# Replacing the down projection's operands one inner pair at a time in a fused attention and MLP kernel

### What is the reference?

```python
def _L0_ffn_ref(x, ...):
    def _dequant(qweight, scales, qzeros, g_idx):
        w = (qw[:, None, :] >> shifts[None, :, None] & 15).reshape(-1, qweight.shape[1])
        z = ((qz[:, :, None] >> shifts[None, None, :] & 15) + 1).reshape(qzeros.shape[0], -1)
        return (w - z[g_idx]) * scales[g_idx]
    h = _silu(xf @ Wg) * (xf @ Wu)      # Wg, Wu: 1024 x 2752
    out = h @ Wd                        # Wd: 2752 x 1024
x = _layernorm(x + attention(x))        # x: 2048 x 1024
x = _layernorm(x + ffn(x))
```

### What does the change do?

The down units' two halves are dealt with apart. `halves` makes two of the four differences before any store of the unit has landed, writing one into a buffer of its own (`d_diff`), and issues three stores; then come `sums_last`, the block sum of the running column, and only then `sums` with the other two differences and the last store. The layout in memory becomes four arrays by operand (`wa`, `wb`, `wx`, `wc`). Units are dealt to columns in groups of six to five columns, two in the first. The last chunk's first three blocks of token rows are requested ahead of the chunk's loads of x. In the down products the window of inner pairs slides: three pairs for each token pair in the first three visits, two in the last, and an operand's pair is replaced by its successor at the last step that uses it. VectorE adds the last product of a corner from PSUM straight into `e_y`, and GpSimd adds the partial sum to `e_y` before that. The last two token tiles are finished in another order, and the last tile is normalised and stored in two halves, by VectorE and ScalarE.

```diff
-    def combine(self, pool, u):
+    def halves(self, pool, u):
...
+            pool.wait_ge(self.zeroed, 1)
+        pool.tensor_tensor(out=self.diff[:, :], in0=a[:, BANK:HID], in1=a[:, 0:BANK], op=ALU.subtract
+                           ).then_inc(self.combined, 1)
+        pool.dma_start(self.d["wb"][i], b[:, :]).then_inc(self.stored[u % 3], 16)
+        pool.wait_ge(self.combined, 4 * i + 1)
+        pool.tensor_tensor(out=a[:, BANK:HID], in0=b[:, BANK:HID], in1=a[:, BANK:HID], op=ALU.subtract
+                           ).then_inc(self.combined, 1)
+        pool.dma_start(self.d["wx"][i], self.diff[:, :]).then_inc(self.diff_out, 16)
+        pool.wait_ge(self.combined, 4 * i + 2)
+        pool.dma_start(self.d["wa"][i], a[:, :]).then_inc(self.stored[(u - 1) % 3], 16)
+    def sums(self, pool, u):
+        b, i = self.val[u % 3], (u - UNITS_IN) // 2
+        pool.wait_ge(self.stored[u % 3], self.store_count(u) - 16)
+        pool.tensor_tensor(out=b[:, BANK:HID], in0=b[:, BANK:HID], in1=self.diff[:, :], op=ALU.subtract
+                           ).then_inc(self.combined, 1)
+        pool.wait_ge(self.combined, 4 * i + 3)
+        pool.tensor_tensor(out=b[:, 0:BANK], in0=b[:, 0:BANK], in1=b[:, BANK:HID], op=ALU.subtract
+                           ).then_inc(self.combined, 1)
+        pool.wait_ge(self.combined, 4 * i + 4)
+        pool.dma_start(self.d["wc"][i], b[:, :]).then_inc(self.stored[u % 3], 16)
...
+            if c == CHUNKS - 1:
+                self.dq.all_stored(sp, UNITS_EARLY)
+                gu.load_tokens(sp, 0)
+                for s in range(2):
+                    sp.wait_ge(self.xe_out[s], 32 * TT // 2)
+                gu.load_tokens(sp, 1)
+                gu.load_tokens(sp, 2)
             for t in range(TT):
...
+def window(j):
+    visit, tp = divmod(j, TOKEN_PAIRS)
+    first = DEEP * tp // TOKEN_PAIRS + DEEP * visit
+    return range(first, first + DEEP - (visit == VISITS - 1))
+RUNS = window(PAIRS - 1).stop
...
-FIRST_SPLIT = {"B11": 292, "T2": 294, "T1": 296, "B21": 299, "T3": 300, "T4": 301, "B22": 302}
+    return len(window(jj - FIRST_PAIR)) if jj >= FIRST_PAIR else QUAD
+def weight_loads(jj):
+    return sum(len(parts(i - FIRST_PAIR)) if i >= FIRST_PAIR else 1 for i in range(jj % 2, jj + 1, 2))
+FIRST_SPLIT = {"B11": 298, "T2": 299, "T1": 300, "B21": 301, "T3": 302, "T4": 303, "B22": 304}
...
+SPLITS = sorted([(at, 0, name) for name, at in FIRST_SPLIT.items()] +
+                [(position(USED_BY[name], HALVES, last_step(r - DEEP)) + 4, r, name)
+                 for r in range(DEEP, RUNS) for name in USED_BY])
...
+        first, s, runs = r % INNER, r % DEEP, 1 if r else DEEP
+        sp.dma_start(self.td[name].bitcast(F32)[:, 1, s:s + runs, :],
+                     self.d[src][first:first + runs, :, bass.ts(col, BANK)].rearrange("i p c -> p i c")
+                     ).then_inc(self.td_in[name], 16)
...
-        return range(UNITS_IN + (j - 1) * SLOTS // 18, UNITS_IN + j * SLOTS // 18) if 1 <= j <= 18 else range(0)
+        group, i = divmod(j - 1, 5)
+        first = UNITS_IN + 6 * group + (i + 1 if i else 0)
+        return range(first, min(first + (1 if i else 2), UNITS)) if 1 <= j <= 18 else range(0)
...
-            if last and j == TILES - 2:
+            if last and j == TILES - 1:
+                self.load_third(sp, 0, "T1")
                 self.dq.all_stored(sp, UNITS)
+                sp.wait_ge(self.dq.diff_out, 16 * INNER)
                 self.load_third(sp, 0, "B11")
                 self.load_third(sp, 0, "T2")
-            if last and j == TILES - 1:
-                self.load_third(sp, 0, "T1")
             self.load_weights(sp, jj + 2)
             if last and j == TILES - 1:
...
+        def operands(step, names):
+            for r in range(DEEP, RUNS):
+                if last_step(r - DEEP) == step:
+                    for name in names:
+                        self.load_third(sp, r, name)
         for j in range(PAIRS):
-            g, tp, _ = of_pair(FIRST_PAIR + j)
-            last, after = tp == TOKEN_PAIRS - 1 and g < len(SETS) - 1, tp == 0 and g > 0
-            if after:
-                for name in ("T4", "B22"):
-                    self.load_third(sp, g, name)
-            if last:
-                for name in ("B11", "T2", "T1", "B21"):
-                    self.load_third(sp, g + 1, name)
+            visit, tp = divmod(j, TOKEN_PAIRS)
+            operands(j, ("B11", "T2"))
+            operands(j - 1, ("T4", "B22"))
+            operands(j, ("T1", "B21"))
             if j + 2 < PAIRS:
                 self.load_weights(sp, FIRST_PAIR + j + 2)
-            if last:
-                self.load_third(sp, g + 1, "T3")
-            if g == 0 and 1 <= tp + 1 < TOKEN_PAIRS and tp + 1 > 1:
+            operands(j, ("T3",))
...
-            for u in self.units(h, j - 2):
+            units = self.units(h, j - 2)
+            for u in units:
                 self.dq.finish(pool, u, u + 1)
+            self.sums_last(pool, jj)
+            for u in units:
                 if u >= UNITS_IN and u % 2:
-                    self.dq.combine(pool, u)
-            self.sums_last(pool, jj)
+                    self.dq.sums(pool, u)
...
+            if corner == "21":
+                pool.wait_ge(self.p1s_done, jj + 1)
+                if visit:
+                    pool.wait_ge(self.c21_done, full(jj - TOKEN_PAIRS))
+                n, y, e = 3 * j, self.y[2 * tp + 1][:, 0:BANK], self.p1s[s]
+            elif corner == "12":
+                pool.wait_ge(self.u2_done, full(jj))
+                if visit:
+                    pool.wait_ge(self.c12_done, jj - TOKEN_PAIRS + 1)
+                n, y, e = 3 * j + 1, self.y[2 * tp][:, BANK:HID], self.u2[s]
             else:
-                pool.wait_ge(self.c12_done, jj + 1)
-                y, e = self.y[2 * tp][:, BANK:HID], self.u2[s]
-            pool.wait_ge(self.y_sum, 3 * j if corner == "22" else 3 * j + 1 + (corner == "12"))
+                pool.wait_ge(self.u3_done, full(jj))
+                if visit:
+                    pool.wait_ge(self.c22_done, full(jj - TOKEN_PAIRS))
+                n, y, e = 3 * j + 2, self.y[2 * tp + 1][:, BANK:HID], self.u3[s]
+            pool.wait_ge(self.y_sum, n)
...
             if j + 1 < PAIRS:
                 self.sums_first(pool, jj + 1)
-            if j:
-                add(jj - 1, "21")
-                add(jj - 1, "12")
             add(jj, "22")
             if j + 1 < PAIRS:
                 self.sums_last(pool, jj + 1)
-            if g == len(SETS) - 1 and tp:
+                add(jj + 1, "21")
+                add(jj + 1, "12")
+            if visit == VISITS - 1 and tp:
                 rstd(2 * tp - 2)
                 rstd(2 * tp - 1)
-        add(FIRST_PAIR + PAIRS - 1, "21")
-        add(FIRST_PAIR + PAIRS - 1, "12")
-        rstd(NKEY - 2)
-        rstd(NKEY - 1)
+        rstd(LAST_ROWS[2])
+        rstd(LAST_ROWS[3])
...
+        def last_corner(jj):
+            tp = of_pair(jj)[1]
+            y = self.y[2 * tp + 1][:, BANK:HID]
+            dve.wait_ge(self.y_sum, 3 * (jj - FIRST_PAIR) + 3)
+            dve.tensor_tensor(y, ps[:, 3 * (jj % 2) + 2, :], y, ALU.add).then_inc(self.c22_done, 1)
+        def last_rows(t):
+            jj = FIRST_PAIR + PAIRS - 1
+            dve.wait_ge(self.c12_done, jj + 1)
+            step.mark(dve.bn_stats(self.stats[:, t, 1, :], self.y[t][:, BANK:HID]))
+            step.wait()
+            mv, rstd = self.mv[:, t, :], self.rstd[:, t:t + 1]
+            dve.bn_aggr(mv, self.stats[:, t, :, :].rearrange("p h s -> p (h s)")).then_inc(self.var_done, 1)
+            dve.wait_ge(self.rstd_done, row_order(t))
+            dve.tensor_scalar(self.y[t][:, BANK:HID], self.y[t][:, BANK:HID], mv[:, 0:1], rstd, ALU.subtract, ALU.mult
+                              ).then_inc(self.last_normed[1], 1)
...
-                dve.tensor_tensor(self.p1s[s][:, :], self.p1s[s][:, :], b, ALU.add).then_inc(self.c21_done, 1)
+                y = self.y[2 * of_pair(jj)[1] + 1][:, 0:BANK]
+                dve.wait_ge(self.y_sum, 3 * j3 + 1)
+                dve.tensor_tensor(y, b, y, ALU.add).then_inc(self.c21_done, 1)
             elif third and name == "P3":
-                dve.wait_ge(self.u2_done, full(jj))
-                dve.tensor_tensor(self.u2[s][:, :], self.u2[s][:, :], c, ALU.add).then_inc(self.c12_done, 1)
+                y = self.y[2 * of_pair(jj)[1]][:, BANK:HID]
+                dve.wait_ge(self.y_sum, 3 * j3 + 2)
+                dve.tensor_tensor(y, c, y, ALU.add).then_inc(self.c12_done, 1)
```

More of the change, by code:

```diff
@@ L171, in store @@
         eng.wait_ge(self.scaled, u + 1)
[L172 to L177, removed]
         w = int(name == "up")
@@ L204, in store_count @@
     @staticmethod
     def store_count(u):
-        return 16 * len([v for v in range(u % 3, u + 1, 3)]) + 16 * len([v for v in range(u % 3, u + 1, 3) if v >= UNITS_IN])
+        return 16 * sum(1 + (v >= UNITS_IN and v % 2) for v in range(u % 3, u + 1, 3))
```

(110 more changed lines are left out.)

115 lines of the change are left out of this document (55 added, 60 removed).

### Where does the old version spend its time?

The page is one execution under the profiler, slowest core; times in us unless marked ns, Lnnn a source line. Parts: engine busy times, 40 slices in busy tenths (PEclk is TensorE's granted clock), DMA queues, the critical chain, the costliest instruction groups (busy, mean ns, idle before and its releaser), DMA issues.

```text
span 1802.8 us, 21891 instructions
## 1 busy us (share of the span) xinstructions
PE 1690.4 (94%) x7680; PEld 1388.2 (77%) x7680; DVE 1284.6 (71%) x1677; ACT 599.9 (33%) x990; POOL 942.7 (52%) x887
## 2 busy tenths in 40 slices
PE   8999899968999999999999998998989899999995
PEld 7888677756888888878888776877768688787774
DVE  7567777845878876644777676868768776877865
ACT  4223233323533333223433232322243423423433
POOL 5232534762456463451246666566637465655675
PEclk9999999998999999999999998998999999999998
DMA  6666463674445554443544545545364512414232
GB/s 217 216 211 230 137 224 126 245 278 152 162 134 193 192 173 157 158 153 135 187 134 167 183 173 177 206 157 199 146 210 171 202 54 88 140 53 167 84 123 94
DMA packets 109677, 297.93 MB, mean 165 GB/s; under 512 B 10517, under 2 KB 34289, under 8 KB 103168
## 3 DMA queue, kind: packets, MB, share of 16 engines
q1 hardware_dynamic: 82048, 194.93, 30.9%
q0 software_dynamic: 27088, 98.45, 16.5%
q10 hardware_dynamic: 432, 3.15, 0.5%
HBM read 198.37 MB, written 98.38 MB: 165 GB/s over the span
## 4 chain that ended last, share of the span: by engine, by line
PE 54%; POOL 13%; DVE 11%; DMA 11%; issue 8%; ACT 2%; SPq 0%; DVEq 0%; POOLq 0%; ACTq 0%
PE ps L90 18%; PE ps L91 17%; PE ps L92 17%; DMA wd<-d_val 4%; POOL e_y L1450 2%; DVE c_s L1235 2%; POOL c_sf L1246 1%; DMA d_sz<-table_up,idx_in 1%; POOL c_sf L1250 1%; PE ps L1283 1%; DVE d_val L158 1%; DVE b_stats L542 1%; DVE b_neg_max L786 1%; POOL c_sf L1269 1%; DVE d_q L144 1%
## 5 line engine op out<-in xcount | busy, mean ns | idle before, releaser
L1235 DVE TENSOR_TENSOR c_s<-c_sf,c_s 128x512 fp32r<-128x512 f32 (+2 forms) x296 | 228.4, 772 | 138.6 <-ACT c_s L1229 134.4
L1229 ACT ACTIVATE c_s<-c_sf 128x512 fp32r<-128x512 f32 (+2 forms) x296 | 169.0, 571 | 395.1 <-PE ps L92 304.8
L90 PE MATMUL ps<-c_T,c_s 128*128 128x512 f32 x680 | 271.7, 400 | 29.2 <-DVE c_s L1235 29.2
L91 PE MATMUL ps<-c_T,c_s 128*128 128x512 f32 x680 | 269.5, 396 | 0.0
L92 PE MATMUL ps<-c_T,c_s 128*128 128x512 f32 x680 | 268.9, 395 | 0.0
L90 PE MATMUL ps<-c_B,c_s 128*128 128x512 f32 x528 | 207.7, 393 | 0.2 <-DVE c_s L1235 0.2
L91 PE MATMUL ps<-c_B,c_s 128*128 128x512 f32 x528 | 206.4, 391 | 0.0
L92 PE MATMUL ps<-c_B,c_s 128*128 128x512 f32 x528 | 206.4, 391 | 0.0
L90 PEld LDWEIGHTS ps<-c_T,c_s 128*128 128x128 f32 x680 | 130.3, 192 | 60.1 <-DVE c_s L1235 32.6
L1235 DVE TENSOR_TENSOR c_s<-c_wf,c_s 128x512 fp32r<-128x512 f32 x130 | 127.7, 982 | 56.8 <-ACT c_s L1229 55.8
L1450 POOL TENSOR_TENSOR e_y<-e_y,c_u 128x512 f32<-128x512 f32 x64 | 90.6, 1416 | 127.8 <-DVE c_u L1613 118.3
(11 more groups left out here) (184 smaller groups left out, 3844.5 us busy)
## 6 DMA issues: line engine op xcount, KB each, us to landing
c_wf<-w_in SPq DMA_DIRECT2D x42, 1024.0 KB, 7.4
hs<-c_h SPq DMA_DIRECT2D x88, 256.0 KB, 2.9
w_in<-d_val POOLq DMA_DIRECT2D x48, 448.0 KB, 6.7
c_hf<-hs SPq DMA_DIRECT2D x24, 768.0 KB, 4.8
wd<-d_val POOLq DMA_DIRECT2D x22, 512.0 KB, 6.9
wt<-d_val POOLq DMA_DIRECT2D x22, 512.0 KB, 3.8
e_T<-wt SPq DMA_DIRECT2D x12, 768.0 KB, 6.0
a_x_f<-xT SPq DMA_DIRECT2D x32, 256.0 KB, 6.7
```

The costliest lines, as they stand in the source:

```text
L90: pe.matmul(out, lhs[0], rhs[0], start=first, stop=False, skip_group_check=chained)
L91: pe.matmul(out, lhs[0], rhs[1], start=False, stop=False, skip_group_check=chained)
L1229: act.activation(self.s_hl[b % 4][:, 0, 0:depth(jj), :], src, ACT.Copy).then_inc(self.shi_done, 1)
L1235: dve.tensor_tensor(self.s_hl[b % 4][:, 1, 0:k, :], src, self.s_hl[b % 4][:, 0, 0:k, :].bitcast(F32), ALU.subtract).then_inc(self.slo_done, 1)
```

### How long did it take before?

| what | us |
|---|---|
| TensorE busy, of the span 1802.8 | 1690.4 (94%) |
| VectorE busy | 1284.6 (71%) |
| GpSimd busy | 942.7 (52%) |
| ScalarE busy | 599.9 (33%) |
| TensorE's wait for the token rows `c_xs`, one time, up to 411.3 us | 16.0 |
| TensorE's waits for VectorE's low part `c_s`, from 985 to 1340 us | 26.3 in 6, longest 7.6 |
| the same from 1340 to 1770 us | 10.7 in 7, longest 5.1 |
| TensorE's waits for VectorE's `c_u`, from 1340 to 1770 us | 8.0 in 12, longest 1.0 |
| GpSimd's idle time before `combine`'s first difference (L193), until a store of `d_val` landed | 65.1 in 10 |
| VectorE's idle time before centring a unit (L158), until a store of `d_val` landed | 28.0 in 3 |

### What did the forecast say?

The prediction took TensorE to bound the kernel and counted its waits and slow stretches. Its terms, -32 - 9 - 7 - 6 + 6 = -48 us, gave 1753 us, range 1735 to 1776.

### What happened to the run time?

The kernel now needs 1.0% less time.

The changed kernel takes 1783.97 us (median of four runs, 1780.54 to 1785.22) against 1801.57 us: ratio 0.9896, 95% interval 0.9878 to 0.9914, 17.6 us faster. The forecast was 1753 us with a range from 1735 to 1776 us. The profiled execution of after was its fastest (span 1778.5 us) and that of before its slowest (1802.8), so the two traces differ by 24.3 us; what follows splits those 24.3.

What follows compares the result with a forecast made beforehand.

Steps and rivals of the forecast that it cites:

- The down units' stage: Down units, 985 to 1320 us: block sum no longer stands behind GpSimd's waits for stores; 32 us of about 40 lost.
- the earlier token rows: Token rows at 411 us: request goes out at about 393.5 us, so TensorE's 16.0 us wait shrinks by 9.
- The end: After the last matmul: no GpSimd additions and only half-width steps, 7 us less.
- the last visit's price: Last visit of down products: two pairs give TensorE 9.5 us a step, VectorE and GpSimd about 10 each; 6 us given back.
- The splits: Down products: operand splits no longer come in bursts, which held TensorE some 10.7 us; 6 us taken.
- its slow case: Last visit's steps 15 us or more, clock drops, later first loads stall down products, dequantizing stalls move: about 1815 us; slower 0.04.

### Why the prediction missed: the last visit

Of the 48 us forecast 24.3 came between the two traces.

**The down units' stage: right, and undersized.** The forecast took 32 us from the block sum that stood behind waits for stores, and 9 from the earlier token rows, 41 in all; 49.2 were gained before the first down matmul. The token rows gave 9.8 (TensorE resumes at 401.56 us instead of 411.34, after a wait of 9.7 us instead of 16.0), so the rest gave 39.4. TensorE's waits for `c_s`, 26.3 us from 985 to 1340 us before, are gone up to the first down matmul, and the clock stayed at 1.00 over the whole stretch from 440 to 1286 us, where it had been 0.95 from 985 to 1320. The forecast had worked out a loss of 40 us there and took 32 of it. GpSimd's wait for a store of the unit did not vanish; it fell from 70.4 us in 11 to the 19.9 us of this row (its second two differences, idle time and times), and now stands behind the block sum instead of ahead of it. The units are also dealt to the columns in another way, and no run tells the two apart:

```profile
  DMA wb<-d_val: 19.9, 6
```

**The end: right.** 7 us were forecast, 5.5 came. The two last additions on GpSimd are gone from the end, and the last tile is normalised in halves of 0.81 and 0.55 us side by side where one of 1.24 us stood:

```profile
1770.73 0.81 ACT L1606 ACTIVATE e_y<-e_y,e_neg_mean,e_rstd 128x512 f32<-128x512 f32 x1 [0.88 <-POOL e_neg_mean L565]
1770.74 0.55 DVE L1661 TENSOR_SCALAR e_y<-e_y,e_mv,e_rstd 128x512 f32<-128x512 f32 x1 [1.57 <-POOL e_neg_mean L565]
```

**The failing step: the last visit's price.** The forecast saw that the last visit would have 9.5 us of matmuls a step beside about 10 us of work on VectorE and on GpSimd, and gave back 6 us for it. The loss of the visit's last 7 steps over their matmuls rose from 7 to 34 us, by 28. This is the main cause of the small gain. The error was to take the sum of an engine's work as the length of the step. VectorE was busy 79.3 us in those 7 steps (11.3 a step) and GpSimd 64.2 (9.2), and a step took 14.5. VectorE's sum was itself too low in the forecast: its list left out the operand splits, which the sliding window puts into this visit too (9 in the 7 steps, 7.2 us). But even 11.3 us a step would have been only 13 us over the matmuls. The two engines work in their programs' order and wait for each other in turn. One step of the changed kernel's timeline (start, duration, engine, line, operation, tiles, idle before and its releaser):

```profile
1716.22 0.74 POOL L1305 TENSOR_TENSOR c_sf<-c_hf 128x256 f32<-128x256 f32 x1
1717.03 0.73 POOL L1309 TENSOR_TENSOR c_sf<-c_sf,c_hf 128x256 f32<-128x256 f32 x1
...
1718.36 0.43 DVE L1294 TENSOR_TENSOR c_s<-c_sf,c_s 128x256 fp32r<-128x256 f32 x1 [4.01 <-ACT c_s L1288]
...
1720.08 1.28 DVE L552 BATCH_NORM_STATS2 e_stats<-e_y 128x6 f32<-128x512 f32 x2
...
1722.24 1.41 POOL L1525 TENSOR_TENSOR e_y<-e_y,c_u 128x512 f32<-128x512 f32 x1 [3.80 <-DVE c_u L1679]
1722.30 0.47 PE L90 MATMUL ps<-e_T,c_s 128*128 128x512 f32 x1 [1.80 <-DVE c_u L1679]
...
1726.63 1.41 POOL L1525 TENSOR_TENSOR e_y<-e_y,c_u 128x512 f32<-128x512 f32 x1 [0.87 <-DVE c_u L1675]
...
1730.33 0.58 POOL L563 TENSOR_TENSOR e_rstd<-e_var_eps,minus_half 128x1 f32<-128x1 f32 x1
1730.98 0.19 POOL L565 TENSOR_TENSOR e_neg_mean<-e_neg_mean,e_rstd 128x1 f32<-128x1 f32 x1
1731.12 0.73 POOL L1305 TENSOR_TENSOR c_sf<-c_hf 128x256 f32<-128x256 f32 x1
```

GpSimd makes block sums at 1716.22 and again at 1731.12, 14.9 us later. VectorE had been idle for 4.01 us until ScalarE had made the high part of the new sums; GpSimd was then idle for 3.80 us until VectorE, behind an eviction and a row's statistics, had made its partial sum; TensorE waited for the same sum. The roots end just where the next block sums begin.

The runs size the parts. With the short visit first and x1's rows requested a step earlier, the steps of two pairs are bare, without rows to finish: they take 11.3 us instead of 14.5. These 11.3 us are 1.7 more than before the change. In these 68 us TensorE waits only where VectorE's queue holds operand splits, 14 in six steps with 11.2 us; between them it did 66 matmuls in 14.8 us without a wait. So the new order of additions shows no price of its own in bare steps, and the splits are the likely one; no run moved them out. In the last visit the two steps with five splits between them took 16.6 and 16.3 us, but the two behind them, with none, still 14.9. So finishing the rows in the loop, which bare steps without splits don't have, is the main part. Whether the old order of additions would have done better beside it no run shows.

With the statistics cut to 8 of 512 values alone the seven steps came down from 101.2 to 89.6 us and the kernel to 1769.5 us; with the roots moved behind the next block sums alone, to 97.4; with both, to 85.9 and 1766.0 us. So the statistics are the largest piece found, neither engine's part is the whole, and some 2.7 us a step stay open. With three pairs in the last visit, that is with the short visit first, the last steps took 17.0 us against 15.3 before the change. They hold 16 splits with 13.2 us of VectorE's time, where 3.9 us stood before, and no run tells these from the new order.

Part of the loss is the clock. Its mean was 0.90 over the last visit, so TensorE stood at the lower of its two levels for about a fifth of the 105 us, with waits of up to 2.6 us around it. In 101 of them it was busy 80.6 us for 297 matmuls that need 67 at 0.227 us, and idle for 20.4. An estimate from the mean clock is 10 us lost by it. With the roots moved alone TensorE waited no less, and the 3.8 us came with a clock of 0.95: here it paid in the clock alone to shift where the waits fall.

**A missed cost in the first visit.** The forecast counted only operand splits there. GpSimd's additions of a step were moved ahead of VectorE's, so they need x1's rows a step sooner, while SyncE still requests them behind the next step's loads. GpSimd waited 27.3 us in 6 waits, the longest 5.4:

```profile
POOL e_y L1525 <- DMA e_y<-x_scratch: 27.3, 6, 5.4
```

The first visit's steps took 16.4 us for 14.3 us of matmuls. With the rows requested one step earlier alone they took 14.5, the visit was 9 us shorter and the kernel took 1772.8 us. The same wait hid what the place of the short visit is worth: with the short visit first alone the kernel stayed at 1783.2 us, with the earlier rows as well it took 1766.7.

**The splits: right in the middle, given back at the start.** 6 us were forecast from operand splits that no longer come in bursts. Between the ninth and the twenty-fifth step the loss fell from 9.6 to 5.0 us. But the first load is now of three pairs for all seven operands and is split later, and VectorE does those splits, 1.74 to 1.97 us each, around the first down matmuls. Up to VectorE's first eviction of P2, 19.5 us after the first down matmul, TensorE did 55 matmuls that need 12.5 us: 7 us lost, 3.6 of it idle, the rest at a mean clock of 0.83. Before, it did 27 in 7.0 us, 0.9 lost. The forecast had this only in its slow case. It is read from the trace; no run took it apart. The first row is that stretch; the others lead to TensorE's longest wait in it:

```profile
1286.70:1306.22 19.52, 15.91 (x55) 11.46 (x53) 16.50 (x18) 8.44 (x12) 8.64 (x5) 0.83 0.49 185
```

```profile
1293.44 1.74 DVE L1253 TENSOR_TENSOR e_T<-e_T 128x1536 fp32r<-128x1536 f32 x1
...
1295.58 1.74 DVE L1253 TENSOR_TENSOR e_T<-e_T 128x1536 fp32r<-128x1536 f32 x1
...
1295.70 0.50 PE L90 MATMUL ps<-e_B,c_s 128*128 128x512 f32 x1 [2.12 <-DVE c_s L1294]
```

### What carries over to other kernels?

When TensorE's share of a repeated step is shortened, don't compare it with each other engine's sum of work. Walk once round the loop of engines that hand work to each other in program order, with the waits, and compare with that length (here sums of 11.3 and 9.2 us made a step of 14.5). List for each engine also the work that the change moves into the step (here the operand splits). Put the short pass where the least finishing work lies. And when additions are moved earlier in one queue, look up the transfers that feed them: the request must move by as much, or the wait only changes its name.

### What did the runs show of the hardware?

VectorE's operations with both inputs in SBUF vary with what GpSimd does. A low part of 128x256 took 0.43 us with GpSimd idle and 0.92 us under one of its additions, in the same step:

```profile
1719.73 0.43 DVE L1294 TENSOR_TENSOR c_s<-c_hf,c_s 128x256 fp32r<-128x256 f32 x1 [0.35 <-ACT c_s L1288]
...
1726.63 1.41 POOL L1525 TENSOR_TENSOR e_y<-e_y,c_u 128x512 f32<-128x512 f32 x1 [0.87 <-DVE c_u L1675]
1726.80 0.68 DVE L1691 TENSOR_TENSOR e_y<-ps,e_y 128x512 f32<-128x512 f32 x1
1727.40 0.92 DVE L1294 TENSOR_TENSOR c_s<-c_sf,c_s 128x256 fp32r<-128x256 f32 x1
```

The eviction from PSUM at 1726.80, with one input in SBUF, ran under the same addition in its usual 0.68 us, while the low part behind it ended at 1728.32, 0.28 us after the addition's end at 1728.04. The Trainium skill, page "SBUF — State Buffer", section "Who interferes with whom", says that a VectorE instruction with two SBUF inputs contends with a GpSimd instruction that reads SBUF, one with a single SBUF input doesn't, and that the second to issue waits until the first is done. This trace agrees that the low part is held up and the eviction not. Whether the whole instruction waits it leaves open: the held one ended 0.28 us after the addition, less than the 0.43 us that it takes alone. Such a hold makes a sum of an engine's shortest durations too small where both engines are at work; how much of the last visit's loss it makes was not measured.
